# Overlapped stage boundaries, and the butterfly weights folded on GpSimd inside two FFN stages instead of the state-space stage

## The diff under test

- `pool_setup` no longer folds. FFN 0 folds the up stages and FFN 1 the down stages on POOL, about one stage a group, and POOL's FFN pipeline is fully unrolled. The folding buffers move from `XB` to the end of the arena, and their weight loads move in SP's queue with them. The high stages of the bias are folded in the drain of FFN 0.
- The outer loop over the layers is unrolled. `in_turn` alternates the drain steps of one stage with the ramp steps of the next on each engine, and waits for a whole stage become waits at the first use (`once(m, 0)`) for what is needed there. PSUM banks and arena areas of neighbouring stages are made distinct for it.
- The preparation of linear attention and of the butterfly FFN (transposes of weights, bias columns, the second layer's rope table) moves into the FFN pipelines.
- `coupled`, which forms the input of L1, runs in FFN 1 only; before, both layers ran it.
- The sums of linear attention over eight products (`summed`) are given `is_transpose=True`.

```diff
-            pool_compose(pool)
...
-        def pipeline(eng, steps, last, stages, first, rounds, unroll=2):
-
-            def step(n, parity, inside):
-                for lag, f in stages:
-                    if inside or 0 <= n - lag < steps:
-                        f(n - lag, (parity - lag) % unroll)
-            for n in range(-1, first):
-                step(n, n % unroll, False)
-            hold(eng, s.held)
-            with eng.Fori(0, rounds) as q:
-                for k in range(unroll):
-                    step(q * unroll + (first + k), (first + k) % unroll, True)
-            for n in range(first + unroll * rounds, last):
-                step(n, n % unroll, False)
-
+        NH = len(HT)
+
+        class Pipeline:
+
+            def __init__(self, eng, steps, stages, first, rounds, unroll):
+                self.eng, self.steps, self.stages = eng, steps, stages
+                self.first, self.rounds, self.unroll = first, rounds, unroll
+                self.after = first + unroll * rounds
+
+            def step(self, n, parity=None):
+                for lag, f in self.stages:
+                    if parity is not None:
+                        f(n - lag, (parity - lag) % self.unroll)
+                    elif 0 <= n - lag < self.steps:
+                        f(n - lag, (n - lag) % self.unroll)
+
+            def loop(self):
+                if self.rounds == 0:
+                    return
+                hold(self.eng, s.held)
+                with self.eng.Fori(0, self.rounds) as q:
+                    for k in range(self.unroll):
+                        self.step(q * self.unroll + (self.first + k), (self.first + k) % self.unroll)
+
+        MEET = ("abababab", "ababab", "abababab", "ababab", "abbabab")
+
+        def in_turn(parts):
+
+            for n in range(-1, parts[0].first):
+                parts[0].step(n)
+            for a, b, order in zip(parts, parts[1:], MEET):
+                a.loop()
+                drain, lead = a.after, -1
+                for which in order:
+                    if which == "a":
+                        a.step(drain)
+                        drain += 1
+                    elif lead < b.first:
+                        b.step(lead)
+                        lead += 1
+                for n in range(lead, b.first):
+                    b.step(n)
+            last = parts[-1]
+            last.loop()
+            for n in range(last.after, last.steps + 4):
+                last.step(n)
+
+        def once(m, k):
+            return isinstance(m, int) and m == k
 
         def tiles(eng, stages):
 
-            pipeline(eng, TILES, TILES + 4, stages, 8, 6, unroll=4)
+            return Pipeline(eng, TILES, stages, 8, 6, 4)
...
-            hold(act, s.held)
-            act.preload_act_table_set("natural_log_exp_and_others")
-            tiles(act, ((2, turned_q), (2, turned_k), (0, squares), (4, turned_o), (3, turned_p), (0, rnorm), (2, values), (2, exponentials)))
+            return tiles(act, ((2, turned_q), (2, turned_k), (0, squares), (4, turned_o), (3, turned_p), (0, rnorm), (2, values), (2, exponentials)))
...
+            def tables(m, par):
+                if base == 0 and once(m, 2):
+                    pool_rope(pool, 1)
+
+            def composed(m, par):
+                if m == 0:
+                    pool.wait_ge(*((s.wc, 1) if base else (s.cweights, 16)))
+                for n in COMPOSED[base // GROUPS].get(m, ()):
+                    pool_compose(pool, n)
+
+            def bias(m, par):
+                if m == GROUPS - 1:
+                    pool_compose(pool, STAGES * (base // GROUPS + 1) - 1)
+                if base == 0 and m == GROUPS - 1:
+                    pool_bias(pool)
+
+            return Pipeline(pool, GROUPS, ((0, lambda m, p: pool_rstd(pool, base, m, p)), (-1, shifted), (0, tables), (0, composed), (1, bias)), GROUPS - 1, 0, 2)
+
+        def after_state_space(eng):
 
             eng.wait_ge(s.t2, 8)
             with_buffers(eng)
-            with eng.Fori(0, DEPTH) as l:
-                eng.wait_ge(s.att_weights, l * N_ATT + N_ATT)
-                each(eng, l)
-                attention(eng, l * TILES)
-                eng.wait_ge(s.att_res, l * TILES + TILES)
-                eng.wait_ge(s.ffn_weights, l * N_FFN + N_FFN)
-                ffn(eng, l * GROUPS)
-                eng.wait_ge(s.m_res, l * GROUPS + GROUPS)
-                hold(eng, s.held)
...
+        def pool_compose(pool, n):
+
+            pool.wait_ge(bw[n % 2], 16 * (n // 2 + 1))
+            if n < STAGES:
+                butterfly_stage(pool, n, wu, bwr[:, n % 2, :], cmp, False, 1 << n, s.bu_t, s.bu_y)
+            else:
+                butterfly_stage(pool, n - STAGES, wdT, bwr[:, n % 2, :], cmp, True, 1 << (2 * STAGES - 1 - n), s.bd_t, s.bd_y)
+
+        COMPOSED = ({0: (0,), 1: (1,), 3: (2,), 4: (3, 4), 5: (5,), 6: (6,), 7: (7,)}, {m: (STAGES + m,) for m in range(STAGES - 1)})
...
+            def prepare(m, par):
+
+                if base == 0 and once(m, 2):
+                    pe.wait_ge(s.l1_weights, 16 * 3)
+                    pe.wait_ge(s.oT, TILES)
+                    for j in range(3):
+                        pe.transpose(PS[:, BANK_IN, j * P:(j + 1) * P], wq1[:, j, :], ident[:, :])
+                    pe.wait_ge(s.bb_y, LO_BITS)
+                    pe.transpose(PS[0:LO, BANK_IN, 3 * P:3 * P + HI], b_hi[0:HI, :], ident[0:HI, 0:HI]).then_inc(s.wt_ps, 1)
+                if base > 0 and once(m, 2):
+                    pe.wait_ge(s.oT, DEPTH * TILES)
+                    pe.wait_ge(s.bb_y, STAGES)
+                    pe.matmul(PS[:, BANK_IN, 0:HI], srow[0:LO, :], b_lo[0:LO, :], start=True, stop=True).then_inc(s.wd_ps, 1)
+
+            return Pipeline(pe, GROUPS, ((1, up(0)), (2, down), (1, up(1)), (0, lambda m, p: pe_turn_back(pe, base, m, p)), (1, up(2)), (-1, turn), (0, prepare)), 3, 2, 2)
...
-            pipeline(dve, GROUPS, GROUPS + 2, ((0, lambda m, p: dve_stats(dve, base, m, p)), (0, lambda m, p: dve_center(dve, base, m, p)), (2, residual), (2, coupled),
-                                               (1, hidden(0)), (1, hidden(1)), (1, hidden(2))), 3, 2)
...
+            return Pipeline(dve, GROUPS, ((0, lambda m, p: dve_stats(dve, base, m, p)), (0, lambda m, p: dve_center(dve, base, m, p)), (2, residual),
+                                          (2, coupled if base else nothing), (1, hidden(0)), (1, hidden(1)), (1, hidden(2)), (0, prepare)), 3, 2, 2)
...
-                        x = pe.matmul(PS[:, 4, i * P:(i + 1) * P], QT[:, i, d, :], ident[:, :], start=(d == 0), stop=(d == HD1 - 1))
+                        x = pe.matmul(PS[:, 6, i * P:(i + 1) * P], QT[:, i, d, :], ident[:, :], start=(d == 0), stop=(d == HD1 - 1), is_transpose=True)
...
-                pool.wait_ge(s.c_x3, GROUPS)
+                within(pool, s.c_x3, 0, m + 1)
...
-            stage_weights(sp, 0, 2)
...
-                if l == 0:
-                    stage_weights(sp, 2, 2 * STAGES)
-
-                sp.wait_ge(*((s.m_res, GROUPS * l) if l else (s.t2, 8)))
+                if l:
+                    stage_weights(sp, 2, STAGES)
+
+                sp.wait_ge(*((s.m_res, GROUPS * (l - 1) + 1) if l else (s.t2, 8)))
                 sp.wait_ge(s.buffers, 9)
                 for t in range(4):
                     copy_shifted(sp, l, t)
+                wait(sp, s.m_res, GROUPS * l)
...
+                stage_weights(sp, STAGES * l, STAGES * l + 2)
...
+            stage_weights(sp, STAGES + 2, 2 * STAGES)
             for m in range(GROUPS):
-                sp.wait_ge(s.x_in, DEPTH * GROUPS - GROUPS + m + 1)
+                sp.wait_ge(s.x_in, m + 1)
                 sp.wait_ge(s.g_tp, DEPTH * GROUPS + m - 1)
...
-            attention_layers(pe, pe_attention, pe_ffn)
-            pe_linear(pe)
-            pe_butterfly(pe)
+            after_state_space(pe)
+            in_turn((pe_attention(pe, 0), pe_ffn(pe, 0), pe_attention(pe, TILES), pe_ffn(pe, GROUPS), pe_linear(pe), pe_butterfly(pe)))
...
-            pool_layers(pool)
-            pool_bias(pool)
-            pool_linear(pool)
-            pool_butterfly(pool)
+            pool_enter(pool)
+            in_turn((pool_attention(pool, 0), pool_ffn(pool, 0), pool_attention(pool, TILES), pool_ffn(pool, GROUPS), pool_linear(pool), pool_butterfly(pool)))
```

More of the change, by code:

```diff
@@ L671, in qk @@
             def qk(t, par):
+                if once(t, 0):
+                    pe.wait_ge(s.att_weights, N_ATT * (L // TILES + 1))
+                    within(pe, s.g_x, 0, L // TILES * GROUPS)
+                    within(pe, s.g_h, 0, L // TILES * GROUPS)
                 landed(pe, hc, L, t, par)
@@ L681, in turn_qk @@
             def turn_qk(t, par):
+                if once(t, 0):
+                    within(pe, s.m_hid, 0, L // TILES * GROUPS * NH)
                 within(pe, s.qk_rot, L, t + 1)
@@ L828, in cosines @@
             def cosines(t, par):
+                if once(t, 0):
```

(89 more changed lines are left out.)

118 lines of the change are left out of this document (56 added, 62 removed).

## What the kernel has to compute

```python
# x: [4, 1024, 128]; two layers L0, L1, each with an adaptive layer norm ahead of both halves
h = _layernorm(x) * (1 + ca) + sa
x = x + ga * ssm(h)                       # L0: state space
h = _layernorm(x) * (1 + cb) + sb
x = x + gb * ffn(h)                       # L0: twice (DEPTH = 2) local attention, then a gated FFN
h = _layernorm(x) * (1 + ca) + sa         # (modulation of L1 from here)
x = x + ga * linear_attention(h)          # L1: 16 heads of 8
h = _layernorm(x) * (1 + cb) + sb
x = x + gb * butterfly_ffn(h)             # L1
# ssm: y = causal convolution of h with K(t) = sign(t) * sum_s exp(t * A_log) * (C.T * B), plus h * D
# ffn, twice:
q, k, v = split(shift_token(x) @ wqkv)            # 8 heads of 64
q, k = rotary_xpos(l2norm(q) * qs, l2norm(k) * ksc)
x = x + local_attention(q, k, v, window=64) @ wo
a, g = split((layernorm(shift_token(x)) * lg + lb) @ w1 + b1)
x = x + (a * gelu(g)) @ w2 + b2
# linear_attention: softmax(Q) @ (softmax(K) @ V) for each token over its 16 heads of 8
# butterfly_ffn: each of 9 stages mixes pairs of the 512 hidden features
h = h @ W_exp + b_exp
h = butterfly(h, up_weights, 512)
h = gelu(h + up_bias)
h = butterfly(h, down_weights, 512)
y = h @ W_con + b_con + down_bias
```

## The kernel as it stood

| what | value |
|---|---|
| time, median of 3 | 1171.59 us (1171.21 to 1174.08) |
| profiled execution | 1166.87 us, span 1165.0 us |
| busy over the span: PE, DVE, POOL, ACT | 958.3, 784.3, 624.1, 587.6 us |
| state space with set-up: start to about 126 us; DVE busy from 80 to 120 us | 38.03 of 40 us |
| attention 0, FFN 0 | to about 430 us, to about 522 us |
| attention 1, FFN 1 | to about 826 us, to about 915 us |
| linear attention, butterfly FFN | to about 1075 us, to 1165 us |

### One profiled run, no edit

How to read it: one execution, slowest core, us unless ns; L and a number is a source line. 1 busy time by engine, 2 the same in 40 slices (tenths; PEclk the granted TensorE clock), 3 DMA queues, 4 the chain that set the end, 5 groups by cost and what they waited for, 6 DMA issues and landing times.

```text
span 1165.0 us, 23466 instructions
## 1 busy us (share of the span) xinstructions
PE 958.3 (82%) x8069; PEld 659.8 (57%) x8069; DVE 784.3 (67%) x1601; ACT 587.6 (50%) x1337; POOL 624.1 (54%) x363
## 2 busy tenths in 40 slices
PE   2594499999999869876999999998688567776886
PEld 1493157777777644422677777776443357665443
DVE  3979567777777735644777777776366298995442
ACT  2635267777777633213777777776322132120442
POOL 2899476676766612214766667674121168776210
PEclk9996599999999999996999999999899788998899
DMA  8232111211111120001111111111000000000001
GB/s 264 92 109 90 27 37 36 48 34 44 36 35 45 30 58 1 0 3 33 42 39 44 34 46 34 43 37 28 10 1 18 10 19 19 10 0 1 10 27 37
DMA packets 40478, 44.51 MB, mean 38 GB/s; under 512 B 12179, under 2 KB 27486, under 8 KB 40030
## 3 DMA queue, kind: packets, MB, share of 16 engines
q1 hardware_dynamic: 38140, 43.46, 13.7%
q10 hardware_dynamic: 2274, 0.26, 0.2%
HBM read 18.27 MB, written 2.10 MB: 17 GB/s over the span
## 4 chain that ended last, share of the span: by engine, by line
PE 60%; POOL 12%; issue 11%; DVE 10%; ACT 3%; SPq 2%; DMA 1%; DVEq 1%; POOLq 0%; ACTq 0%
PE PS L674 6%; PE PS L721 5%; PE PS L679 5%; PE PS L702 5%; PE PS L675 5%; POOL XB L314 5%; PE PS L1121 5%; PE PS L735 5%; PE PS L710 4%; PE PS L686 4%; PE PS L1264 2%; PE PS L729 2%; PE PS L1270 2%; PE PS L920 2%; PE PS L695 2%
## 5 line engine op out<-in xcount | busy, mean ns | idle before, releaser
L853 POOL TENSOR_TENSOR arena<-arena,ropes 128x1024 f32<-128x1024 f32 x64 | 214.0, 3344 | 210.4 <-DVE arena L825 210.4
L860 POOL TENSOR_TENSOR arena<-arena 128x1024 f32<-128x1024 f32 x64 | 151.2, 2363 | 7.3 <-issue 2.4
L807 DVE TENSOR_REDUCE floor<-arena 128x16 f32<-128x1024 f32 x64 | 78.1, 1220 | 94.3 <-ACT arena L761 94.3
L780 ACT ACTIVATE arena<-PS,mxs 128x128 f32<-128x128 f32 x512 | 139.0, 391 | 0.1
L900 POOL TENSOR_TENSOR rsg<-mvg,mhalf 128x4 f32<-128x4 f32 x32 | 32.3, 1008 | 167.0 <-DVE mvg L896 166.6
L761 ACT ACTIVATE arena<-PS 128x1024 f32<-128x1024 f32 x64 | 65.7, 1027 | 84.6 <-PE PS L675 84.6
L674 PE MATMUL PS<-wqkv,arena 128*128 128x512 f32 x128 | 77.7, 691 | 25.0 <-DVE arena L825 15.1
L832 DVE TENSOR_TENSOR arena<-arena,ropes 128x1024 f32<-128x1024 f32 x64 | 82.5, 1289 | 11.5 <-DVE arena L825 10.9
L843 DVE TENSOR_REDUCE mxs<-PS 128x8 f32<-128x1024 f32 x64 | 78.3, 1224 | 16.5 <-PE PS L702 13.1
L940 ACT ACTIVATE arena<-PS,b1c 128x512 f32<-128x512 f32 (+1 forms) x48 | 33.0, 687 | 110.3 <-PE PS L921 110.3
L735 PEld LDWEIGHTS PS<-arena,wo 128*128 128x128 f32 x512 | 66.9, 191 | 32.7 <-issue 29.0
(11 more groups left out here) (210 smaller groups left out, 2035.7 us busy)
## 6 DMA issues: line engine op xcount, KB each, us to landing
arena<-arena SPq DMA_DIRECT2D x128, 130.0 KB, 2.3
XB<-in_L_ffn_up_weights SPq DMA_DIRECT2D x9, 512.0 KB, 3.6
XB<-in_L_ffn_down_weights SPq DMA_DIRECT2D x9, 512.0 KB, 3.6
arena<-XA SPq DMA_DIRECT2D x128, 32.0 KB, 1.9
arena<-in_L_attn_x SPq DMA_DIRECT2D x2, 1024.0 KB, 6.8
arena<-XB SPq DMA_DIRECT2D x8, 256.0 KB, 2.3
out_x<-arena SPq DMA_DIRECT2D x8, 256.0 KB, 2.3
wqkv<-in_L_ffn_wqkv SPq DMA_DIRECT2D x2, 768.0 KB, 4.5
```

The costliest lines, as they stand in the source:

```text
L780: x = act.activation(EX[:, par % 2, k, :], PS[:, 4 + k // PAIRS, (k % PAIRS) * P:(k % PAIRS + 1) * P], ACT.Exp, bias=mxs[:, k:k + 1])
L853: pool.tensor_tensor(QS, QN[:, par % 2], tab, ALU.mult).then_inc(s.qk_s, 1)
L860: pool.tensor_tensor(QR.rearrange(halves, x=2), QC.rearrange(halves, x=2), QS.rearrange(halves, x=2)[:, :, ::-1, :], ALU.add).then_inc(s.q ...
```

## Expected

It named three limits: VectorE slowed by folding in the state-space stage, TensorE idle at boundaries, and two-instruction sums in linear attention. 20 + 50 + 10 - 8 = 72 us, from 1171.6 to about 1100 us, range 1066 to 1130.

## Timing with the edit

The edit saved 5.3% of the run time.

The changed kernel takes 1110.84 us (median of 4, 1109.63 to 1112.04) against 1172.36 us beside it: ratio 0.9474, 95% interval 0.9456 to 0.9493, so 61.5 us faster.

The account below looks back on a forecast made before the run.

Parts of the forecast that it names:

- State space: State-space stage, 80 to 120 us: with GpSimd's folding gone from beside VectorE, the stage gets 20 us shorter (12 to 28).
- main row: State-space stage: eight VectorE subtract-and-scale instructions, 1484 ns each beside the folding, fall from 11.2 to about 3.2 us in all.
- The folding in the FFN stages: FFN stages: 81 us of folding mostly fits GpSimd's gaps; late inverse deviations and slower VectorE may cost 8 us.
- The feared case: FFN stages: every fold delays the next group's inverse deviation in full, 81 us; whole case about 1191 us, slower 0.04.
- The transposed sums: Linear attention: sums take one instruction a product instead of two; only 10 us counted, VectorE being nearly as busy.
- The boundaries: Stage boundaries: of some 59 us TensorE idle time, alternating drain and ramp wins back most, plus a little slow clock: 50 us.

## Review

### Why the prediction came out right in sum, and wrong in its largest term

The forecast was 1100 us (1066 to 1130) and the kernel takes 1110.84 us: 61.5 us gained where 72 were expected. The main cause of the gain is the folding's leaving the state-space stage. With the folding and its loads put back there and all else kept, the kernel took 1132.49 us, 21.6 us more, net of what the folding costs in the FFN stages. Behind it stand the boundaries with 21 us, the transposed sums with 7 us, and an instruction left out of FFN 0 with 7 us.

- **State space, expected 20 us, measured 24.6.** Right in its cause, with its main row misread. Some of VectorE's instructions wait while GpSimd works: an add of two SBUF operands took 1263 ns beside the folding and takes 698 ns without, and a multiply with one input in PSUM 680 and 685 ns, as long in both. The forecast's own row, eight instructions of 1484 ns on average (a multiply-and-add from SBUF to SBUF, which it called subtract-and-scale), was read as slowed by the folding. Only three of the eight ran beside it, at 1.2 to 1.4 us each. The longest, 4.63 us, started just ahead of GpSimd's product for the rope table, which stood behind the folding in GpSimd's queue and ran from 116.33 to 120.84 us, and ended 0.09 us after it. The folding thus costs VectorE time twice: beside it, and by pushing other long GpSimd work to where VectorE ends the stage. Without it the eight take 340 ns each. With the folding's weight loads kept in the stage and only its arithmetic left out, attention starts at 107.98 us instead of 129.73: 21.7 us are GpSimd's arithmetic and what it delays. Against the changed kernel (103.64 us) the run with the loads starts attention some 4 us later, a cost that the forecast did not have; TensorE's clock was lower there for a while, so how much of it is the loads' own is open. The Trainium skill's page "SBUF — State Buffer", in "SBUF: two separate sides", says that VectorE in a two-port mode, or with two SBUF inputs beside a GpSimd instruction that reads SBUF, shares one port pair with GpSimd as an exclusive lock for a whole instruction, and in "Who interferes with whom" that VectorE with at most one SBUF input outside its two-port modes stays clear of it. The add and the multiply above agree (1263 against 698 ns, 680 against 685 ns); whether the multiply-and-add, which has one SBUF input, ran in a two-port mode no run here shows.
- **The folding in the FFN stages, expected to cost 8 us, measured 4.4.** Right in kind, half the size: with its arithmetic left out there, the trace is 4.4 us shorter. Of the 167 us of GpSimd's waiting that the forecast counted on for the whole program, 99.7 us lay in the two FFN stages, and the folding's arithmetic there takes 78.5 us. GpSimd's idle time ahead of its inverse deviations between 430 and 476 us is 26.4 us without and 6.9 us with the folding. The feared case, each fold delaying a group in full, did not come: a fold of about 4.4 us fits into a group period of 9.0 us, in which TensorE is busy nearly throughout (43.1 of the 46 us from 430 to 476 us). VectorE is slower only where both inputs lie in SBUF: the instruction that forms L1's input takes 1077 ns in FFN 1 beside the folding and 752 ns without.
- **The transposed sums, expected 10 us, measured 7.4 by the traces and 9.4 by the times.** Right. As plain matmuls they take 512 instructions, as transposes 256, of the same 0.29 us. The 29 us of TensorE's busy time that this saves are worth only a quarter to a third of that, as VectorE is busy nearly throughout that stage (75.9 of the 80 us from 900 to 980 us): its period falls from 17.1 to 16.4 us. The Trainium skill's page "Perfetto Trace Analysis", in "Transposes", advises to run a logical transpose as a transpose; here it pays even for sums over eight of them.
- **The boundaries, expected 50 us, measured about 21. This is the step that failed.** It took TensorE's idle time at each boundary as what alternating could win back. Measured between marks on either side, with the sums as plain matmuls at the last two: 3.7 us of 8.0 into FFN 0, 12.9 of 12.5 into attention 1 (2.3 of it the left-out instruction's, the last point below), 0.4 of about 8 into FFN 1, 4.8 of 16.6 into linear attention, and -0.5 of 14.3 into the butterfly. Only one boundary gave what its idle time promised. The granted clock at the four boundaries whose stretches are shown went from 0.77, 0.71, 0.61 and 0.78 to 0.88, 0.83, 0.86 and 0.73 (averages of its two levels, 1.2 and 2.4 GHz, as a share of the higher); what that alone is worth was not measured. Alternating drain and ramp steps puts one stage's step behind a waiting step of the other in an engine's queue. VectorE waits 12.94 us for FFN 1's last down projection, which stands on TensorE behind linear attention's first group; and one group of linear attention takes 25.8 us instead of 16.4, because the butterfly's first statistics stand ahead of its products on VectorE and wait for a copy behind 8.42 us of products on GpSimd. With all drains ahead of all ramps, but the finer waits kept, those two boundaries are as long within 0.6 us, the ones into attention 1 and FFN 1 are 5.4 and 3.5 us longer, and the whole kernel takes 1119.03 us: alternation is worth 7.4 us, with intervals that leave it between about 3 and 11. The other 14 us or so are a remainder, argued and not shown: finer waits and work moved ahead of the boundaries were not undone one by one.
- **A term the forecast lacked: 7 us.** L1's input is now formed in FFN 1 only. With it formed in FFN 0 too, the trace is 7.1 us longer and that stage's period 10.4 instead of 9.0 us, though TensorE is its busiest engine. The diff showed it; it was not priced. Part of it is the folding's: the instruction takes 1237 ns in FFN 0 beside the folding, against 752 ns in FFN 1 without.

By the spans 24.6 - 4.4 + 7.4 + 7.1 + 21.3 = 56.0 of 57.2 us. The terms are not fully apart: about 1.8 us of the missing term, the left-out instruction, lie at the boundaries and are counted there too, so some 3 us of the gain are not placed. That the time came within 11 us of the forecast is luck: a boundary term 29 us too large stood beside three that erred the other way, the state space by 4.6, the folding's cost by 3.6 and the missing term by 7 us. With 21 us for the boundaries and its other terms as they were, the forecast would have been 20 + 21 + 10 - 8 = 43 us of gain, about 1129 us, at the edge of its range. What was not tried is a queue order at the last two boundaries that avoids both stalls.

### What to carry to other kernels

Idle time of the busiest engine at a stage boundary is a ceiling, not a forecast: write down for each engine's queue what stands behind the first step that must wait, and price the stall that this hands to the other stage. Work on GpSimd that reads SBUF is cheap where VectorE reads PSUM and where it fills waiting time, and dear beside a stage whose end VectorE sets with operands in SBUF. Ask also what stands behind it in GpSimd's queue, and what that will run beside. An instruction dropped from a loop is worth a price of its own even when another engine is busier, and a diff should be read for it.

### What the runs showed of the hardware

- Some of VectorE's small instructions are stretched most: one on 128 x 16 elements (the second refinement of the deviations) took 930 ns on average in the kernel before and 174 ns after. Two of its four runs ended at 102.05 and 110.44 us, where GpSimd's folding instructions of 1.29 us ended at 102.03 and 110.42 us; the first, with no GpSimd instruction beside it, took 0.17 us.
- Eight transposes that accumulate into one PSUM region take one TensorE instruction each, 273 ns in the median, where plain float32 matmuls of 128 x 128 by the same identity take two of 275 ns.
- With 18 more loads of 512 KB in the state-space stage attention started only 4.3 us later, though transfers then ran at 151 GB/s from 10 to 100 us instead of 46; VectorE's instructions were as fast (707 against 698 ns, 342 against 340 ns).
